# Early-fusion transformer layer on one core: the second normalisation of the shared remaining rows is made by ScalarE instead of GpSimd

## Chip, cores and metric

One core of one Trainium2 chip runs the whole kernel in one launch. The metric is device time in microseconds (us) from the first to the last instruction of a run and what lies around them; lower is better. Engines are called TensorE (PE, its weight loads PEld), VectorE (DVE), ScalarE (ACT), GpSimd (POOL) and SyncE (SP, which issues the DMAs).

## What is computed

For 64 images: each 3x224x224 image is cut into 196 patches of 16x16, embedded to 256 features, a bias and positions added, and 77 text rows are put behind them, which gives 273 rows of 256 per image. Then:

```python
h = concatenate([tokens(x), txt], axis=1)              # (64, 273, 256)
a = layernorm(h)                                       # eps 1e-5, no weights
q, k, v = a @ Wq.T, a @ Wk.T, a @ Wv.T
y = softmax(q @ k.T) @ v + a
h = h + y / norm(y)
b = layernorm(h)                                       # the second normalisation
out = h + (silu(b @ wg.T) * (b @ wu.T)) @ wd.T         # hidden size 768, int weights / 127
```

A layernorm here is one multiply and one add per element once the row's mean and variance are known: `b = h * rstd + shift` with `shift = -mean * rstd`, both one number per row.

## The kernel before

**Tiling.** The 273 rows of an image are two full tiles of 128 rows (T = 2, called MAIN) and 17 remaining rows (REM). The remaining rows of four images, a quad, share one tile of 68 rows (RROWS), so they are handled once per quad: there are 16 quads. Tiles with `_rem` in their names are these. h after attention is `h_mid` in the profile (in the code `h2` for the two full tiles and `h2_rem` for the shared one); its normalised form is `z_norm` (`z`) and `z_norm_rem` (`z_rem`).

**Staging.** The work is a software pipeline of slots, one per image, written out by hand for each engine: `odd_slot` and `even_slot` exist once per engine, and `each_slot` puts them in order. Four slots (one quad) form the body of a hardware loop of 14 rounds; three slots stand before it, and the slots of the last quad and the end of the one before it stand behind it in straight code. A slot does the attention of image n and the feed-forward of image m = n - 1. The normalised rows of image n are thus made at the end of slot n and used at the start of slot n + 1. For a slot with `last_j` (the fourth image of a quad, always an odd slot) this includes the shared 68 rows; the even slot behind it has `m_last` set and runs its feed-forward on 324 columns (256 + 68) instead of 256. Behind the last slot (END) follows a tail that has only the feed-forward of the last image.

**Order around the change, by engine.** Each engine runs its instructions strictly in the written order, and semaphores (`wait_ge`) tie them together.

- VectorE, end of an odd slot: `h2_statistics` (L1332) makes mean and variance of the two tiles and, with `last_j`, of the shared tile.
- GpSimd: `inverse_std_and_shift(1, ...)` (L464) makes `rstd` and `shift` of all tiles at once, the last of its four small operations (L479) raising `shifted[1]`; then `normalise_z` (L495) for t = 0 and 1; then, with `last_j`, `normalise_z_rem` (L499); then `x_lo` twice (L503) and `x_rem_lo` (L508), which split the next image's x into high and low parts; then the next slot's `copy_rem_probs`.
- TensorE, start of the even slot behind it: `scores(n, 0)`, `scores(n, 1)`, then `transpose_z` (L679) for f = 0 and 1, `scores(n, 2)`, the transposes of the embedding, and the first feed-forward product (`gate`). `transpose_z` waits for three things before its first transpose.
- ScalarE, end of the odd slot: `projection_hi` twice, `fill_hi(1)`, `x_part`, `x_rem_part`, `fill_hi(2)`. Start of the even slot: `move_pixels(k + 1, 2)` (L1016), a copy of 84x896 pixels, then `tokens_hi` of z for f = 0 and 1 (these are `z_T_hi` in the profile and wait for the transposes), then the exponentials of the three score tiles.
- VectorE, start of the even slot: maxima of score tiles 0 and 1, then the low parts of z (`z_T_lo`), which free TensorE for the embedding's transposes.

The waits of `transpose_z` in the code:

```python
if f == 0:
    pe.wait_ge(normed[1], T * m + T)
    if last:
        pe.wait_ge(normed_rem[1], quad + 1)
pe.wait_ge(tp_split, use - 1)
```

ScalarE writes into `z_rem` earlier in the same slot as well: `squares_rem` (L1046) uses it as a place for squares that nobody reads.

Of the kernel before, what the change touches and what calls it, by code (L numbers as in the profile page):

```python
# [8 lines left out]
ALU = mybir.AluOpType  # L9
ACT = mybir.ActivationFunctionType  # L10
# [7 lines left out]
def fusion_layer(nc, x, txt, w_embed, b_embed, pos_embed, wq, wk, wv, w_gate, w_up, w_down, out):  # L18
# [14 lines left out]
    T = 2  # L33
# [3 lines left out]
    RROWS = QUAD * REM  # L37
# [110 lines left out]
    with ExitStack() as ctx:  # L148
        def sb(name, shape, dt=F32):
            return ctx.enter_context(nc.sbuf_tensor(name, shape, dt))  # L150

        def sem(name):
            return ctx.enter_context(nc.semaphore(name))
# [38 lines left out]
        z_rem = sb("z_norm_rem", [RROWS, dim])  # L192
# [8 lines left out]
        h2_rem = h2_all[0:RROWS, 2 * T]  # L201
# [11 lines left out]
        bias = z[:, 0]  # L213
# [3 lines left out]
        rstd = [sb(f"rstd{i}", [P, T + 1]) for i in range(2)]  # L217
        neg_mean = [sb(f"minus_mean{i}", [P, T + 1]) for i in range(2)]
        shift = [sb(f"minus_mean_rstd{i}", [P, T + 1]) for i in range(2)]
# [50 lines left out]
        shifted = [sem(f"shifted{i}") for i in range(2)]  # L270
        normed = [sem(f"normed{i}") for i in range(2)]
        normed_rem = [sem(f"normed_rem{i}") for i in range(2)]
# [164 lines left out]
        def _(pool):  # L437
# [18 lines left out]
            def copy_rem_probs(n):  # L456
                pool.wait_ge(exped, (T + 1) * n + T + 1)
                pool.sem_inc(pool_passed, 1)
                nc.gpsimd.tensor_copy(
                    probs[:, :, MAIN + REM_PAD:P_WIDE].rearrange("p t (c r) -> p t c r", r=REM_PAD)[:, :, :, 0:REM],  # L460
                    probs[:, :, MAIN:tokens].unsqueeze(2).to_broadcast([P, T + 1, COPIES - 1, REM])
                    ).then_inc(copied, 1)
# [21 lines left out]
            def normalise_x(par, t):  # L484
                nc.gpsimd.tensor_scalar(xn[par][:, t, :], h[par][:, t, :], rstd[0][:, t:t + 1],
                                        shift[0][:, t:t + 1], ALU.mult, ALU.add).then_inc(normed[0], 1)

            def normalise_x_rem(uses_before):
                if uses_before is not None:
                    pool.wait_ge(transposed, uses_before)  # L490
                    pool.sem_inc(pool_passed, 1)
                nc.gpsimd.tensor_scalar(xn_next[:, :], h_next[:, :], rstd[0][0:RROWS, T:T + 1],
                                        shift[0][0:RROWS, T:T + 1], ALU.mult, ALU.add).then_inc(normed_rem[0], 1)
# [2 lines left out]
                nc.gpsimd.tensor_scalar(z[:, t, :], h2[par][:, t, :], rstd[1][:, t:t + 1],  # L496
                                        shift[1][:, t:t + 1], ALU.mult, ALU.add).then_inc(normed[1], 1)

            def normalise_z_rem():  # L499
                nc.gpsimd.tensor_scalar(z_rem[:, :], h2_rem, rstd[1][0:RROWS, T:T + 1],  # L500
                                        shift[1][0:RROWS, T:T + 1], ALU.mult, ALU.add).then_inc(normed_rem[1], 1)

            def x_lo(n, par, t):  # L503
                pool.wait_ge(x_hi, T * n + t + 1)
                nc.gpsimd.tensor_tensor(xs[1][:, t, :], xn[par][:, t, :], xs[0][:, t, :].bitcast(F32),
                                        ALU.subtract).then_inc(x_split, 1)
# [6 lines left out]
            def gather_x_rem(j, quad):  # L513
                pool.wait_ge(x_rem_T_lo, DC * quad + DC)
                pool.sem_inc(pool_passed, 1)
                nc.gpsimd.tensor_copy(x_both[:, :, :, MAIN:tokens],
                                      x_rem_T[:, :, :, REM * j:REM * (j + 1)].bitcast(F32)).then_inc(x_rem_T_set, 1)

            def gather_u_rem(n, j):
                pool.wait_ge(u_split, DC * n + DC)  # L520
                pool.sem_inc(pool_passed, 1)
                nc.gpsimd.tensor_copy(u_rem[:, :, :, REM * j:REM * (j + 1)], uT[:, :, :, MAIN:tokens].bitcast(F32)
                                      ).then_inc(u_rem_set, 1)
# [9 lines left out]
            def hid_lo(m, m_par, c, ff_cols):  # L533
                pool.wait_ge(hid_hi, HC * m + c + 1)
                nc.gpsimd.tensor_tensor(hidT[1][:, c, 0:ff_cols], hid[HID(m_par, c)][:, 0:ff_cols],  # L535
                                        hidT[0][:, c, 0:ff_cols].bitcast(F32), ALU.subtract).then_inc(hid_split, 1)
# [9 lines left out]
            def odd_slot(s):  # L546
                n, m = s.n, s.m

                def low(c):
                    if s.ff:  # L550
                        hid_lo(m, s.m_par, c, s.ff_cols)

                copy_rem_probs(n)
                if s.ahead and not s.last_j:
                    gather_x_rem(s.next_j, s.next_quad)
                low(0)
                if s.ahead:
                    inverse_std_and_shift(0, n + 1, s.last_j, s.quad + 1)
                    for t in range(T):
                        normalise_x(s.m_par, t)  # L560
                    if s.last_j:
                        normalise_x_rem(s.start)
                low(1)
                low(2)
                gather_u_rem(n, s.j)
                inverse_norm(n, s.last_j, s.quad)
                low(3)
                low(4)
                low(5)
                inverse_std_and_shift(1, n, s.last_j, s.quad)  # L570
                for t in range(T):
                    normalise_z(s.par, t)
                if s.last_j:
                    normalise_z_rem()
                if s.ahead:
                    for t in range(T):
                        x_lo(n + 1, s.m_par, t)
                    if s.last_j:
                        x_rem_lo(s.quad + 1)
# [410 lines left out]
        def _(act):  # L990
# [12 lines left out]
            def fill_hi(j, use, bank):  # L1003
                hi_part(fill_view(patT[0], j), fill_bank(bank, j), transposed, use + 1, tp_hi)
# [41 lines left out]
            def squares_rem(quad):  # L1046
                act.wait_ge(y_rem_done, quad + 1)
                nc.scalar.activation(z_rem[:, :], y_rem, ACT.Square, accum_out=ssq[0:RROWS, T:T + 1]
                                     ).then_inc(squared_rem, 1)

            def x_part(n, par, t):
                if t == 0:
                    if above_zero(DC * n):
                        act.wait_ge(weighted, DC * n)
                hi_part(xs[0][:, t, :], xn[par][:, t, :], normed[0], T * n + t + 1, x_hi)
# [52 lines left out]
            def odd_slot(s):  # L1108
                n, m, k = s.n, s.m, s.k

                def tanhs(c):
                    if s.ff:
                        tanh(m, c, s.ff_cols)

                def high(c):
                    if s.ff:
                        hidden_hi(m, s.m_par, c, s.ff_cols)

                for f in range(DC):
                    tokens_hi(zT[0], f, s.ff_cols, s.use(f"z{f}"), s.bank(f"z{f}"))  # L1120
                for t in range(T + 1):
                    exponentials(n, t)
                tanhs(0)
                probs_hi(0, s.use("probs0"), s.bank("probs0"))
                probs_hi(1, s.use("probs1"), s.bank("probs1"))
                tanhs(1)
                high(0)
                if s.ahead:
                    embedding_out(1, k)
                probs_hi(2, s.use("probs2"), s.bank("probs2"))  # L1130
                tanhs(2)
                high(1)
                if s.refill:
                    move_pixels(k + 1, 0)
                weighed_hi(n, 0)
                if s.refill:
                    move_pixels(k + 1, 1)
                weighed_hi(n, 1)
                tanhs(3)
                high(2)  # L1140
                if s.refill:
                    fill_hi(0, s.use("fill0"), s.bank("fill0"))
                squares(n, 0)
                high(3)
                squares(n, 1)
                tanhs(4)
                if s.ahead:
                    for f in range(DC):
                        x_tokens_hi(f, s.next_j, s.use(f"x{f}"), s.bank(f"x{f}"))
                if s.last_j:  # L1150
                    squares_rem(s.quad)
                tanhs(5)
                high(4)
                high(5)
                if s.ahead:
                    x_part(n + 1, s.m_par, 0)
                    projection_hi(n + 1, 0)
                    projection_hi(n + 1, 1)
                if s.refill:
                    fill_hi(1, s.use("fill1"), s.bank("fill1"))  # L1160
                if s.ahead:
                    x_part(n + 1, s.m_par, 1)
                    if s.last_j:
                        x_rem_part(s.quad + 1)
                if s.refill:
                    fill_hi(2, s.use("fill2"), s.bank("fill2"))

            def even_slot(s):
                n, m, k = s.n, s.m, s.k
# [423 lines left out]
```

## Time and profile before

| | |
|---|---|
| Median of three runs | 1647.8 us (1646.36 to 1647.81) |
| The profiled execution | 1647.89 us, its span 1646.1 us |
| Mean granted TensorE clock | 0.986 of full speed |
| Busy share of the span: TensorE, its weight loads | 94%, 92% |
| VectorE, ScalarE, GpSimd | 70%, 57%, 49% |
| Instructions of the normalisation of the shared rows | 16 on GpSimd, 556 ns each |

The span is the time from the first to the last instruction that the profile records; the execution's own time is 1.8 us longer. Busy shares are averages over very different stretches, so they say which engine is nearly full (TensorE), not what ends a wait. In a quad of 97.8 us TensorE is busy for 95.0 us.

### The profile page before, as it was taken

How to read it: one execution, taken by the hardware profiler on the slowest of the kernel's cores; microseconds unless marked ns; L12 is line 12 of the kernel's file. 1: busy time of each engine (PE TensorE's matmuls, PEld its weight loads, DVE VectorE, ACT ScalarE, POOL GpSimd, SP SyncE). 2: the span in 40 equal slices, each digit the busy share in tenths (PEclk: the TensorE clock that was granted, in tenths of full speed). 3: DMA queues.
4: the chain of work that ended last, by engine and by line, in shares of the span. 5: the costliest groups of instructions: out<-in, count | busy, mean ns of one | idle time of the engine just before them, and what ended most of it. 6: DMA issues, size and time to landing. Idle time of an engine off the chain costs nothing.

```text
span 1646.1 us, 40257 instructions
## 1 busy us (share of the span) xinstructions
PE 1553.8 (94%) x11985; PEld 1508.5 (92%) x11985; DVE 1153.8 (70%) x3047; ACT 945.8 (57%) x2717; POOL 814.3 (49%) x1588
## 2 busy tenths in 40 slices
PE   5699999999999999999999999999999999999996
PEld 4599999999999999999999999999999999999986
DVE  3576777777677777676777676777767777777663
ACT  3465565666556566565656556566555656656552
POOL 1254545554545554455464454555454455445453
PEclk9799999999999999999999999999999999999997
DMA  5110212111021211112111011211112121111000
GB/s 165 44 45 21 55 40 59 47 46 39 22 58 47 57 43 44 29 40 59 47 48 50 20 48 46 59 48 45 36 25 59 47 56 44 42 31 41 29 18 15
DMA packets 44159, 74.78 MB, mean 45 GB/s; under 512 B 7060, under 2 KB 41176, under 8 KB 41432
## 3 DMA queue, kind: packets, MB, share of 16 engines
q1 hardware_dynamic: 44120, 74.28, 17.1%
q8 instruction: 21, 0.34, 0.1%
q14 instruction: 18, 0.15, 0.0%
HBM read 47.85 MB, written 17.89 MB: 40 GB/s over the span
## 4 chain that ended last, share of the span: by engine, by line
PE 74%; DVE 8%; issue 8%; POOL 7%; ACT 2%; DMA 1%; POOLq 0%; DVEq 0%; SPq 0%; ACTq 0%
PE attention L618 12%; PE attention L619 11%; PE attention L620 11%; PE feed_forward L756 10%; PE feed_forward L757 9%; PE transposing L623 8%; PE feed_forward L788 5%; PE feed_forward L791 5%; PE transposing L642 3%; POOL rstd L475 2%; DVE bn L1306 1%; POOL hid_T_lo L535 1%; POOL one_over_norm L531 1%; DVE patches_T_lo L1236 1%; DVE feed_forward_parts L1356 1%
## 5 line engine op out<-in xcount | busy, mean ns | idle before, releaser
L535 POOL TENSOR_TENSOR hid_T_lo<-feed_forward_parts,hid_T_hi 128x256 fp32r<-128x256 f32 (+1 forms) x384 | 306.4, 808 | 99.6 <-ACT hid_T_hi L993 99.6
L788 PE MATMUL feed_forward<-w_down_T_hi,hid_T_hi 128*128 128x256 f32 (+1 forms) x864 | 216.8, 290 | 14.7 <-POOL hid_T_lo L535 14.7
L1356 DVE TENSOR_TENSOR feed_forward_parts<-feed_forward_parts,feed_forward 128x256 f32<-128x256 f32 (+1 forms) x384 | 165.1, 430 | 93.4 <-PE feed_forward L757 80.2
L756 PE MATMUL feed_forward<-z_T_hi,w_up_T_hi 128*128 128x256 f32 (+1 forms) x768 | 225.8, 312 | 1.5 <-DVE feed_forward_parts L1348 0.9
L1348 DVE SCALAR_TENSOR_TENSOR feed_forward_parts<-feed_forward_parts,feed_forward 128x256 f32<-128x256 f32 (+1 forms) x384 | 167.1, 435 | 85.3 <-ACT feed_forward_parts L1070 81.3
L756 PE MATMUL feed_forward<-z_T_hi,w_gate_T_hi 128*128 128x256 f32 (+1 forms) x768 | 218.5, 303 | 1.1 <-DVE z_T_lo L1236 1.1
L470 POOL TENSOR_TENSOR minus_mean<-mean_var,minus_one 128x2 f32<-128x2 f32 (+1 forms) x128 | 25.1, 196 | 379.5 <-DVE mean_var L1316 249.1
L993 ACT ACTIVATE hid_T_hi<-feed_forward_parts 128x256 fp32r<-128x256 f32 (+1 forms) x384 | 164.5, 428 | 83.7 <-DVE feed_forward_parts L1356 83.5
L791 PE MATMUL feed_forward<-w_down_T_hi,hid_T_lo 128*128 128x256 f32 (+1 forms) x864 | 211.8, 284 | 0.0
L757 PE MATMUL feed_forward<-z_T_lo,w_up_T_hi 128*128 128x256 f32 (+1 forms) x768 | 208.1, 290 | 0.0
L757 PE MATMUL feed_forward<-z_T_lo,w_gate_T_hi 128*128 128x256 f32 (+1 forms) x768 | 207.8, 289 | 0.0
L1070 ACT ACTIVATE feed_forward_parts<-feed_forward 128x256 f32<-128x256 f32 (+1 forms) x384 | 150.4, 392 | 57.5 <-PE feed_forward L757 53.2
L788 PEld LDWEIGHTS feed_forward<-w_down_T_hi,hid_T_hi 128*128 128x128 f32 (+1 forms) x864 | 160.6, 186 | 18.9 <-POOL hid_T_lo L535 18.8
L993 ACT ACTIVATE z_T_hi<-transposing 128x256 fp32r<-128x256 f32 (+1 forms) x128 | 44.3, 396 | 221.0 <-PE transposing L623 220.9
L791 PEld LDWEIGHTS feed_forward<-w_down_T_hi,hid_T_lo 128*128 128x128 f32 (+1 forms) x864 | 160.2, 185 | 0.0
L756 PEld LDWEIGHTS feed_forward<-z_T_hi,w_up_T_hi 128*128 128x128 f32 x768 | 145.7, 190 | 5.6 <-DVE feed_forward_parts L1348 5.5
L756 PEld LDWEIGHTS feed_forward<-z_T_hi,w_gate_T_hi 128*128 128x128 f32 x768 | 145.6, 190 | 1.5 <-DVE z_T_lo L1236 1.4
L757 PEld LDWEIGHTS feed_forward<-z_T_lo,w_up_T_hi 128*128 128x128 f32 x768 | 146.3, 191 | 0.0
L757 PEld LDWEIGHTS feed_forward<-z_T_lo,w_gate_T_hi 128*128 128x128 f32 x768 | 145.8, 190 | 0.0
L618 PE MATMUL attention<-patches_T_hi,w_embed_hi 128*128 128x392 f32 x384 | 136.9, 356 | 1.2 <-DVE patches_T_lo L1236 1.2
L619 PE MATMUL attention<-patches_T_hi,w_embed_lo 128*128 128x392 f32 x384 | 132.0, 344 | 0.0
L620 PE MATMUL attention<-patches_T_lo,w_embed_hi 128*128 128x392 f32 x384 | 131.3, 342 | 0.0
(153 smaller groups left out, 4819.9 us busy)
## 6 DMA issues: line engine op xcount, KB each, us to landing
raw_pixels<-in_x SPq DMA_DIRECT2D x32, 1176.0 KB
out_h<-result SPq DMA_DIRECT2D x64, 256.0 KB, 2.1
x_rem_stacked<-x_split_rem_hi SPq DMA_DIRECT2D x128, 32.0 KB, 1.9
h<-in_txt SPq DMA_DIRECT2D x64, 60.0 KB, 1.7
x_rem_stacked<-x_split_rem_lo SPq DMA_DIRECT2D x64, 32.0 KB, 2.3
h_rem_next<-in_txt SPq DMA_DIRECT2D x64, 17.0 KB
result<-x_norm_rem_next SPq DMA_DIRECT2D x16, 68.0 KB
h_rem<-h_rem_next SPq DMA_DIRECT2D x16, 68.0 KB
```

Source lines behind the costliest of these rows:

```text
L535: nc.gpsimd.tensor_tensor(hidT[1][:, c, 0:ff_cols], hid[HID(m_par, c)][:, 0:ff_cols], hidT[0][:, c, 0:ff_cols].bitcast(F32), ALU.subtract) ...
L618: nc.tensor.matmul(dst, left[0], right[0], start=start, stop=False)
L619: nc.tensor.matmul(dst, left[1], right[0], start=False, stop=False)
L620: return nc.tensor.matmul(dst, left[0], right[1], start=False, stop=stop)
L756: nc.tensor.matmul(dst, weights[0], right[0], start=start, stop=False)
L757: return nc.tensor.matmul(dst, weights[0], right[1], start=False, stop=stop)
L788: nc.tensor.matmul(dst, hi, wdT[0][:, c, :], start=c == 0, stop=False)
L791: done = nc.tensor.matmul(dst, lo, wdT[0][:, c, :], start=False, stop=c == HC - 1)
L993: nc.scalar.activation(dst, src, ACT.Copy).then_inc(signal, 1)
L1070: nc.scalar.activation(th[c % 2][:, 0:ff_cols], fb[(2 * c) % 3][:, 0:ff_cols], ACT.Tanh, scale=0.5 * INT_SCALE).then_inc(tanh_done, 1)
L1348: nc.vector.scalar_tensor_tensor(ga[c % 2][:, 0:ff_cols], th[c % 2][:, 0:ff_cols], 1.0, fb[(2 * c) % 3][:, 0:ff_cols], ALU.add, ALU.mult). ...
L1356: nc.vector.tensor_tensor(hid[HID(m_par, c)][:, 0:ff_cols], ga[c % 2][:, 0:ff_cols], fb[(2 * c + 1) % 3][:, 0:ff_cols], ALU.mult).then_inc ...
```

## The change

The GpSimd function `normalise_z_rem` and its call are taken away. ScalarE gets a function of the same name: one activation with the function Identity, whose scale is the row's `rstd` and whose bias is the row's `shift`, writing the same tile and raising the same semaphore. It waits for `shifted[1]` and stands at the very end of ScalarE's odd slot, behind `fill_hi(2)`.

```diff
@@ GpSimd
-            def normalise_z_rem():
-                nc.gpsimd.tensor_scalar(z_rem[:, :], h2_rem, rstd[1][0:RROWS, T:T + 1],
-                                        shift[1][0:RROWS, T:T + 1], ALU.mult, ALU.add).then_inc(normed_rem[1], 1)
...
                 for t in range(T):
                     normalise_z(s.par, t)
-                if s.last_j:
-                    normalise_z_rem()
                 if s.ahead:
                     for t in range(T):
                         x_lo(n + 1, s.m_par, t)
@@ ScalarE
+            def normalise_z_rem(n):
+                act.wait_ge(shifted[1], n + 1)
+                nc.scalar.activation(z_rem[:, :], h2_rem, ACT.Identity, bias=shift[1][0:RROWS, T:T + 1],
+                                     scale=rstd[1][0:RROWS, T:T + 1]).then_inc(normed_rem[1], 1)
...
                 if s.refill:
                     fill_hi(2, s.use("fill2"), s.bank("fill2"))
+                if s.last_j:
+                    normalise_z_rem(n)
```

## Rows read from the trace of the kernel before

**Rows 1.** The profile's page: span, TensorE, and the chain that ended last.

```profile
span 1646.1 us, 40257 instructions
...
PE 74%; DVE 8%; issue 8%; POOL 7%; ACT 2%; DMA 1%; POOLq 0%; DVEq 0%; SPq 0%; ACTq 0%
```

**Rows 2.** TensorE's waits, whole run: total us, times, longest.

```profile
PE transposing L623 <- POOL z_norm_rem L500: 10.4, 14, 0.8
...
PE transposing L623 <- POOL z_norm L496: 2.1, 2, 1.5
```

**Rows 3.** The chain of waits in order of time: start, us, what.

```profile
740.35 0.21 POOL minus_mean_rstd L479
...
741.31 0.56 POOL z_norm L496
741.87 0.54 POOL z_norm_rem L500
742.41 0.23 issue
742.64 0.78 PE transposing L623 x6
```

**Rows 4.** Timeline, TensorE, same hand-over: start, us, engine, line, operation.

```profile
741.60 0.28 PE L620 MATMUL attention<-x_T,xw_T_hi 128*128 128x274 f32 x1
742.64 0.43 PE L623 MATMUL transposing<-identity,z_norm 128*128 128x128 f32 x2 [0.75 <-POOL z_norm_rem L500]
```

**Rows 5.** The instructions of line L500, whole run: ns shortest, median, longest.

```profile
L500 POOL TENSOR_SCALAR z_norm_rem<-h_mid,rstd,minus_mean_rstd x16: 555/555/557, 154.7 to 1618.3; 68x256 f32<-68x256 f32 x16
```

**Rows 6.** Timeline, a GpSimd result and TensorE's start behind it.

```profile
737.10 1.00 POOL L535 TENSOR_TENSOR hid_T_lo<-feed_forward_parts,hid_T_hi 128x256 fp32r<-128x256 f32 x1 [0.26 <-ACT hid_T_hi L993]
...
738.15 0.39 PE L788 MATMUL feed_forward<-w_down_T_hi,hid_T_hi 128*128 128x256 f32 x1 [0.71 <-POOL hid_T_lo L535]
```

**Rows 7.** Timeline of the last two of the sixteen hand-overs.

```profile
1524.36 0.56 POOL L500 TENSOR_SCALAR z_norm_rem<-h_mid,rstd,minus_mean_rstd 68x256 f32<-68x256 f32 x1
...
1525.01 0.41 PE L623 MATMUL transposing<-identity,z_norm 128*128 128x128 f32 x2 [0.64 <-POOL z_norm L496]
...
1618.29 0.56 POOL L500 TENSOR_SCALAR z_norm_rem<-h_mid,rstd,minus_mean_rstd 68x256 f32<-68x256 f32 x1
...
1618.95 0.66 PE L623 MATMUL transposing<-identity,z_norm 128*128 128x128 f32 x2 [1.48 <-POOL z_norm L496]
```

**Rows 8.** Timeline, ScalarE around the place of the new instruction.

```profile
739.18 0.94 ACT L1020 ACTIVATE patch_pixels<-raw_pixels 84x896 f32<-84x896 f32 x1
743.17 0.78 ACT L993 ACTIVATE z_T_hi<-transposing 128x324 fp32r<-128x324 f32 x2 [3.05 <-PE transposing L623]
743.83 0.50 ACT L1034 ACTIVATE probs<-attention,minus_max 128x273 f32<-128x273 f32 x1
```

**Rows 9.** ScalarE's groups by form: busy us, mean ns, idle before.

```profile
L1034 ACT ACTIVATE probs<-attention,minus_max 128x273 f32<-128x273 f32 x128 | 62.5, 496 | 14.5 <-DVE minus_max L1264 14.5
L993 ACT ACTIVATE probs_x_T<-attention 128x273 fp32r<-128x273 f32 x128 | 50.8, 397 | 27.5 <-PE attention L734 27.5
...
L1048 ACT ACTIVATE z_norm_rem<-h_mid 68x256 f32<-68x256 f32 x16 | 6.7, 418 | 22.8 <-DVE h_mid L1291 22.8
...
L1020 ACT ACT_TABLE_LOAD x1 | 1.3, 1283 | 0.7 <-PEq L1580 0.7
```

**Rows 10.** Timeline, VectorE and weight loads behind the transposes of z.

```profile
743.65 0.90 DVE L1236 TENSOR_TENSOR z_T_lo<-transposing,z_T_hi 128x324 fp32r<-128x324 f32 x2 [1.28 <-ACT z_T_hi L993]
...
744.20 0.39 PEld L623 LDWEIGHTS transposing<-identity,embedding_T 128*128 128x128 f32 x4 [0.18 <-DVE z_T_lo L1236]
```

**Rows 11.** Timeline, SyncE's issue of the pixels' transfer and ScalarE's first use of it.

```profile
750.68 0.34 SPq L410 DMA_DIRECT2D raw_pixels<-in_x  x1
...
776.63 0.94 ACT L1020 ACTIVATE patch_pixels<-raw_pixels 84x896 f32<-84x896 f32 x1
```

**Rows 12.** ScalarE's waits for the pixels' transfer, whole run.

```profile
ACT patch_pixels L1020 <- DMA raw_pixels<-in_x: 6.9, 1, 6.9
```

## The prediction

> **What bounds the kernel now.** Begin with the page [rows 1]: the span is 1646.1 us, and TensorE holds 74% of the chain that ended last. GpSimd holds 7% of it, so this engine, though half idle, sometimes decides. Next, TensorE's waits [rows 2]: 14 times it waited for the instruction that the change moves, 10.4 us in all, 0.74 us each. There are 16 hand-overs, one per quad; the other two are put down to z_norm, which is looked at below.
>
> Then the chain in order of time at one of the fourteen [rows 3]. GpSimd finishes the shift at 740.35 + 0.21 = 740.56, the second z_norm tile at 741.31 + 0.56 = 741.87, z_norm_rem at 742.41, and TensorE starts 0.23 us later, at 742.64. TensorE's own row [rows 4] shows that its last score product started at 741.60 and ended at 741.88: it has nothing to do for 0.75 us. So z_norm_rem, third in GpSimd's queue, is the last to arrive at a wait that ends TensorE's idleness. It takes 0.555 us in all 16 cases [rows 5], of which 0.54 us lies behind z_norm.
>
> **What the change removes.** One GpSimd instruction per quad, 0.54 us on the path. What is late next is the second z_norm tile at 741.87, just before TensorE is free. How soon does TensorE start behind it? The trace has no such case inside the loop, so I bound it. The shortest release of TensorE by GpSimd nearby is 0.05 us (737.10 + 1.00 to 738.15 [rows 6]); the one of this wait is 0.23 us [rows 3], with the wait for z_norm_rem and its tests behind. If the order of the tests is unlucky, another 0.18 us (their difference) comes on top: 0.41. So TensorE starts between 741.92 and 742.28, a gain of 0.36 to 0.72 us. I take 0.14 us, between the two measured releases, since the wait keeps three conditions but its last one changes: start at 742.01, **gain 0.63 us**. In the fourteen loop cases: 14 x 0.63 = 8.8 us.
>
> The last two [rows 7] lie behind the loop. There z_norm_rem ends at 1524.92 and 1618.85, and TensorE starts at 1525.01 and 1618.95, 0.09 and 0.10 us later, though the profile names z_norm. I read them as waits for z_norm_rem too, since z_norm had ended over 0.6 us before: 0.54 us each, 1.1 us. The other end of the bound is nothing.
>
> **What the change adds.** One activation of 68x256 on ScalarE per quad, behind a wait. ScalarE has finished its odd slot by 739.18, when the pixel copy starts, ends that at 740.12 and then idles until z_T_hi at 743.17, 3.05 us [rows 8]. With the change it stops at the new wait first, until the shift is there: 740.56 plus a release of 0.05 to 0.23 us, so 740.61 to 740.79. Duration: the nearest row is the Square of the same shape, 0.418 us; Exp with one per-row operand takes 0.496 against 0.397 us of a plain copy of the same width, 0.10 us more [rows 9], and two such operands give 0.62 us at most. I take 0.55. It ends between 741.03 and 741.41, at least 0.46 us ahead of z_norm: it is covered, and by the time TensorE looks, that semaphore has long been raised.
>
> Queued behind the new instruction is the pixel copy of the next slot, moved from 739.18 to about 741.3. It takes 0.94 us and ends between 741.97 and 742.35. Behind it stands z_T_hi, which must now be ready earlier: today 0.53 us behind TensorE's start, so at 742.54. The copy is out of the way by 0.19 us in the worst combination of durations. Nobody needs these pixels soon: ScalarE's use of the next transfer is at 776.63, and SyncE's issue of it, at 750.68, waits for a later pixel copy [rows 11]. Without that cover each 0.1 us of lateness would take 0.1 us from the gain.
>
> The other GpSimd work behind (the splits of x) comes 0.54 us earlier, and with it SyncE's transfers of them; nothing is moved on SyncE's queue. VectorE idles 1.28 us before z_T_lo, and z_T_lo releases TensorE's next transposes after 0.18 us of idle weight loads [rows 10]: this chain hangs on the transposes of z and moves with them. No other engine has work here that is not behind them, so I see nothing to eat the 0.63 us later in the quad.
>
> **Sum.** 8.8 + 1.1 = 9.9 us. The profiled execution took 1647.9 us, span 1646.1 and 1.8 around it; 1647.9 - 9.9 = 1638.0. The median of the runs shown is 1647.8, practically the same execution time, so I predict **1637.9 us**. The bounds of the gain: 14 x 0.36 = 5.0 us, and 14 x 0.72 + 1.1 = 11.2 us.
>
> **Rivals.**
>
> *The wait goes over to ScalarE.* Identity and pixel copy now stand between the shift and z_T_hi, with little slack. From 742.54 on, lateness eats the gain; it is gone when they end at 743.17, 0.82 us behind my latest estimate of 742.35. If Identity took twice the bound, 1.23 us, they would end at 740.79 + 1.23 + 0.94 = 742.96, leaving 0.21 us: 15 x 0.21 + 0.5 = 3.7 us, 1644.1 us. For it: the trace has no activation with two per-row operands. Against: no row of this size is near 1.2 us. 6%.
>
> *The quad's time is set elsewhere*, by the transfer of pixels above all, and TensorE waits later instead. Then nothing changes: 1647.8 us. Against: issue at 750.68, use at 776.63 [rows 11], and one wait for this transfer in the whole run, at its start [rows 12]. Other hidden slack counts here too. 5%.
>
> *A table load, the slower side.* The trace has one load of ScalarE's tables, 1.283 us, for Exp, Tanh, Square and the plain copies [rows 9]. If Identity needed other tables, each quad would have two more: one ahead of Identity, in the idle time before the shift, and one ahead of the exponentials, which start at 743.83 right behind z_T_hi [rows 8] with no idle time. The second puts 1.28 us on the path of the scores, the change saves 0.63: 0.65 us worse in 15 quads, 1647.8 + 9.8 = 1657.6 us. It turns from gain to loss when more than 0.63 us of the loads is exposed. For it: no Identity runs in this kernel yet. Against: four functions share one load already. 5%.
>
> The Trainium skill, page "ScalarE: Activation LUTs", section "Table sets: the hidden batching unit", says that cheap functions such as copy and identity are in every set, so that Identity would load nothing. It speaks against this rival; the one load in the trace agrees as far as plain copies go, and for Identity no run here shows it yet.
> The Trainium skill, page "ScalarE: Activation LUTs", section "What ACT_TABLE_LOAD costs", gives a switch the load and a drain of about 1380 ns. Its load agrees with the 1283 ns of the row; no run here shows the drain. By it the rival would cost 2.66 - 0.63, some 2.0 us in each of 15 quads, an estimate of 1678 us.
>
> **How the numbers follow.** The forecast has 84%, the rivals 6, 5 and 5. A measurement of this kernel can tell about 0.2%, 3.3 us: below 1644.5 is faster, above 1651.1 slower. The forecast lies wholly below 1644.5; half of the first rival does too: 87% faster. The other half, the second rival and a little of the third make 8% the same, and 5% are slower. Range: the smallest gain, 5.0 us, gives 1642.8 us; the largest, 11.2 us, gives 1636.6. The three runs before differ by 1.4 us, so I go down to 1635.6 and up to 1643.0, which leaves out the three rivals and little more.
>
> **What would show it.** In the changed profile: TensorE's wait for z_norm_rem gone, in its place one for z_norm of 0.1 to 0.4 us in each loop quad; an Identity of 0.42 to 0.62 us on ScalarE ending before 741.9 in the time of this quad; z_T_hi starting 0.53 us behind TensorE's transposes as today, not behind the pixel copy; one table load in all; each quad about 0.6 us shorter. Wrong if TensorE's idle time before these transposes stays near 0.75 us, if z_T_hi starts late, or if the freed time turns up in another wait of the quad.

## Result, and the profile after

The changed kernel takes 1638.24 us (median of 6 runs, 1634.85 to 1640.90), the kernel before 1648.13 us (6 runs, 1646.36 to 1649.51). The ratio is 0.993, with a 95% interval of 0.9917 to 0.9943: 0.7% faster. The profiled execution took 1637.39 us, its span is 1635.6 us, 10.5 us less than before.

First the hand-over in TensorE's timeline of the changed kernel (start, us, engine, line, operation), the answer to [rows 4]:

```profile
738.85 0.28 PE L614 MATMUL attention<-x_T,xw_T_hi 128*128 128x274 f32 x1
739.24 0.43 PE L617 MATMUL transposing<-identity,z_norm 128*128 128x128 f32 x2
```

From the start of the last score product to the first transpose it is 0.39 us now; before, 742.64 - 741.60 = 1.04 us. That is 0.65 us of gain in one hand-over. The waits of TensorE have no row for z_norm_rem any more, and the one for z_norm is small (waits, total, times, longest), against [rows 2]:

```profile
PE transposing L617 <- POOL z_norm L496: 0.9, 1, 0.9
```

Next GpSimd's timeline at the same hand-over. The shift, the two tiles, and then at once the splits of x:

```profile
737.60 0.20 POOL L479 TENSOR_TENSOR minus_mean_rstd<-minus_mean,rstd 128x3 f32<-128x3 f32 x1
738.01 1.10 POOL L496 TENSOR_SCALAR z_norm<-h_mid,rstd,minus_mean_rstd 128x256 f32<-128x256 f32 x2 [0.21 <-POOL minus_mean_rstd L479]
739.07 1.42 POOL L501 TENSOR_TENSOR x_split_lo<-x_norm,x_split_hi 128x256 fp32r<-128x256 f32 x2
```

The two tiles end at 738.01 + 1.10 = 739.11, and TensorE starts 0.13 us later. In [rows 3] it started 0.23 us behind z_norm_rem.

ScalarE's timeline, the answer to [rows 8], shows what the new instruction displaces:

```profile
737.83 0.60 ACT L1047 ACTIVATE z_norm_rem<-h_mid,minus_mean_rstd,rstd 68x256 f32<-68x256 f32 x1 [1.28 <-POOL minus_mean_rstd L479]
738.33 0.94 ACT L1014 ACTIVATE patch_pixels<-raw_pixels 84x896 f32<-84x896 f32 x1
739.77 0.78 ACT L987 ACTIVATE z_T_hi<-transposing 128x324 fp32r<-128x324 f32 x2 [0.50 <-PE transposing L617]
```

The Identity starts 0.03 us behind the shift, after 1.28 us of waiting, and ends at 738.43, 0.68 us ahead of z_norm. The pixel copy follows and ends at 739.27; z_T_hi starts at 739.77, which is 0.53 us behind TensorE as before. The idle time in front of it has shrunk from 3.05 to 0.50 us: that is what is left of the cover. VectorE's chain hangs on the transposes as before (timeline, VectorE and weight loads, against [rows 10]):

```profile
740.24 0.90 DVE L1237 TENSOR_TENSOR z_T_lo<-transposing,z_T_hi 128x324 fp32r<-128x324 f32 x2 [0.63 <-ACT z_T_hi L987]
...
740.79 0.39 PEld L617 LDWEIGHTS transposing<-identity,embedding_T 128*128 128x128 f32 x4 [0.18 <-DVE z_T_lo L1237]
```

The same 0.18 us of idle weight loads stands ahead of the embedding's transposes, 1.55 us behind the transposes of z, where it was 1.56. Nothing was given back here. ScalarE's groups by form show one table load in the whole run (count, busy us, mean ns):

```profile
L1047 ACT ACTIVATE z_norm_rem<-h_mid,minus_mean_rstd,rstd 68x256 f32<-68x256 f32 x16 | 9.6, 602 | 22.9 <-POOL minus_mean_rstd L479 22.9
...
L1014 ACT ACT_TABLE_LOAD x1 | 1.3, 1283 | 0.7 <-PEq L1581 0.7
```

**Where the 10.5 us of the two profiles lie.** The weight loads of the transposes of z_norm_rem, from the first quad to the fifteenth (number, ns, first and last start), serve as a ruler. The kernel before:

```profile
L623 PEld LDWEIGHTS transposing<-identity,z_norm_rem x30: 137/139/140, 155.6 to 1525.4; 68*128 68x128 f32 x30
```

The changed kernel:

```profile
L617 PEld LDWEIGHTS transposing<-identity,z_norm_rem x30: 137/139/141, 156.1 to 1516.9; 68*128 68x128 f32 x30
```

The last one in these rows is the second of its quad, 0.28 us behind the first, so a quad takes (1525.4 - 155.6 - 0.28) / 14 = 97.82 us before and (1516.9 - 156.1 - 0.28) / 14 = 97.18 after: 0.64 us less, 9.0 us over 14 quads. The first of these transposes comes 0.5 us later in the second profile, although one hand-over lies ahead of it: the start of that execution took over 1 us more. From 1525.4 to the last one, at 1619.7 before, it is 94.3 us, after it 93.7, and behind it 26.4 and 25.0 us. So 10.5 = -0.5 + 9.0 + 0.6 + 1.4. The last term is not the change's doing: of the runs below, spare GpSimd instruction behind has the changed hand-over and needs 26.4 us there as well, and shared rows first on GpSimd has the old one and needs 24.5. The busy times in stretches, near the end of the span, give the granted clock, the third number from the right. The kernel before, and then the changed kernel:

```profile
1630.00:1646.10 16.10, 8.55 (x48) 7.62 (x48) 3.50 (x7) 2.08 (x5) 2.63 (x3) 0.82 0.06 21
```

```profile
1620.00:1635.60 15.60, 7.61 (x52) 6.42 (x50) 4.07 (x8) 2.49 (x7) 3.49 (x4) 0.99 0.06 21
```

The mean clock of the last 16 us was 0.82 of 2.4 GHz in the first and 0.99 in the second. Start and end vary like this from trace to trace: over all the kernels below, the first of these transposes comes at 154.9 to 158.6 us and the stretch behind the last takes 24.5 to 26.5, while the quads of the changed kernel, taken twice, differ by 0.04 us. The experiments are therefore read by the quad's length as well.

### The profile page after: what moved, and what is told of

Read it like the earlier page. It is cut to its first block, busy times and chain, and to the rows that moved or that the text cites. A ratio compares the mean times of both kernels' runs of the same rounds, so it can differ in the third digit from the quotient of the medians.

```text
span 1635.6 us, 40257 instructions
## 1 busy us (share of the span) xinstructions
PE 1552.8 (95%) x11985; PEld 1507.7 (92%) x11985; DVE 1153.8 (71%) x3047; ACT 955.7 (58%) x2733; POOL 805.7 (49%) x1572
## 4 chain that ended last, share of the span: by engine, by line
PE 78%; issue 7%; DVE 6%; POOL 5%; ACT 3%; DMA 1%; POOLq 0%; DVEq 0%; SPq 0%; ACTq 0%
PE attention L612 12%; PE attention L613 11%; PE attention L614 11%; PE feed_forward L750 10%; PE feed_forward L751 9%; PE transposing L617 8%; PE feed_forward L782 6%; PE feed_forward L785 6%; PE transposing L636 3%; POOL hid_T_lo L531 2%; POOL rstd L475 1%; POOL one_over_norm L527 1%; DVE patches_T_lo L1237 1%; DVE feed_forward_parts L1357 1%; ACT patch_pixels L1014 1%
```

## The experiments

**Theory 1.** What counts is how many GpSimd instructions stand between the shift and the last tile that TensorE waits for; the added work on ScalarE is covered. **Rival 2.** The gain comes from GpSimd being relieved in general, so that the splits of x and what follows are early. **Rival 3.** ScalarE is on the path already, and part of a larger gain is lost to it. The table gathers what was measured (ratio of the runs to the kernel before, its 95% interval, and the length of a quad by the ruler above, from one profile each; the changed kernel's two profiles differ by 0.04 us). Each ratio is taken to runs of the kernel before that were made beside it; beside the later runs its median was 1648.8 to 1649.3 us, not 1648.1:

| Run | Median us | Ratio (95%) | Quad us |
|---|---|---|---|
| before | 1648.1 | | 97.82 |
| the change | 1638.2 | 0.9930 (0.9917 to 0.9943) | 97.18 |
| the change again | 1637.8 | 0.9932 (0.9915 to 0.9949) | 97.14 |
| shared rows first on GpSimd | 1647.0 | 0.9986 (0.9973 to 0.9999) | 97.67 |
| spare GpSimd instruction behind | 1639.7 | 0.9952 (0.9934 to 0.9970) | 97.21 |
| spare GpSimd instruction ahead | 1646.9 | 0.9985 (0.9976 to 0.9995) | 97.73 |
| one more on ScalarE | 1639.5 | 0.9939 (0.9926 to 0.9953) | 97.21 |
| three more on ScalarE | 1651.0 | 1.0014 (1.0004 to 1.0023) | 98.05 |
| pixel copy first | 1638.9 | 0.9932 (0.9917 to 0.9947) | 97.20 |
| pixel copy first, three more | 1639.6 | 0.9933 (0.9919 to 0.9946) | 97.21 |
| a full tile on ScalarE too | 1636.6 | 0.9927 (0.9907 to 0.9948) | 97.09 |
| the same, pixel copy behind | 1635.5 | 0.9920 (0.9901 to 0.9938) | 97.07 |
| Identity without scale (one run) | 1640.3 | | 97.20 |
| plain copy (one run) | 1635.7 | | 97.17 |

**The change again.** No edit; it is the yardstick beside the next three.

> The changed kernel once more, beside the next three. Every theory: about 0.994 of the kernel before, TensorE idle about 0.4 us between its last score product and the transposes of z, 16 Identity instructions of 0.60 us.

It came out at 0.9932, with a quad of 97.14 us. From the start of TensorE's last score product to the first transpose it is 0.36 us (0.39 in the first profile). About 0.28 of it is that product itself, so the expectation's "idle about 0.4 us" took the distance of the starts for idle time.

**Shared rows first on GpSimd**, an edit of the kernel before:

```diff
-                for t in range(T):
-                    normalise_z(s.par, t)
                 if s.last_j:
                     normalise_z_rem()
+                for t in range(T):
+                    normalise_z(s.par, t)
```

> The kernel before, with the shared rows normalised ahead of the two full tiles on GpSimd instead of behind them. Theory 1 (what counts is how many GpSimd instructions stand between the shift and the last tile that TensorE waits for, three as before): about the time of the kernel before, 1646 to 1648 us, since TensorE now waits for the second z_norm, with the shorter release of 0.12 us instead of 0.23, 14 x 0.1 = 1.5 us at best. Rival (only the extra wait for the shared tile costs, or its being last): about 1638 us.

It stays near the kernel before: 0.9986, and the quad is 0.15 us shorter. TensorE's waits and the timelines of GpSimd and TensorE:

```profile
PE transposing L623 <- POOL z_norm L496: 10.7, 16, 1.6
```

```profile
741.92 1.09 POOL L496 TENSOR_SCALAR z_norm<-h_mid,rstd,minus_mean_rstd 128x256 f32<-128x256 f32 x2
```

```profile
743.14 0.43 PE L623 MATMUL transposing<-identity,z_norm 128*128 128x128 f32 x2 [0.61 <-POOL z_norm L496]
```

The wait has changed its name and kept most of its size: 0.61 us at this hand-over, against 0.75. TensorE starts 0.13 us behind z_norm (741.92 + 1.09 = 743.01), 0.10 us quicker than behind z_norm_rem in the kernel before. It is the number of instructions that makes the wait; which of them is last moves it by about 0.1 us.

**A spare GpSimd instruction**, behind the tiles or ahead of them, in the changed kernel:

```diff
+            def spare_op():
+                nc.gpsimd.tensor_scalar(spare[:, :], h2_rem, rstd[1][0:RROWS, T:T + 1],
+                                        shift[1][0:RROWS, T:T + 1], ALU.mult, ALU.add)
...
+                if s.last_j:          # ahead
+                    spare_op()
                 for t in range(T):
                     normalise_z(s.par, t)
+                if s.last_j:          # behind
+                    spare_op()
```

> The changed kernel, with a spare GpSimd instruction of the same kind and size put where the old one stood, behind the two tiles; nobody waits for it. It adds 0.54 us to the splits of x and to all that GpSimd does later. Theory 1: the time of the changed kernel, about 1638 us. Rival 2 (the gain comes from GpSimd being relieved, so that the splits of x and their transfers are early): the time of the kernel before, about 1648 us.

> The changed kernel, with the same spare GpSimd instruction ahead of the two tiles. Theory 1: each hand-over is 0.54 us later, 15 or 16 times, 8.6 us: about 1647 us, TensorE idle about 0.93 us before the transposes. Rival 2: the same as with the spare instruction behind the tiles, so the two runs are alike.

Behind the tiles it costs next to nothing: the quad is 97.21 us. Its median is 1.9 us over that of the change again, and by the two intervals, which overlap, this can't be told from nothing; nor can the 0.03 to 0.07 us of its quad over the changed kernel's two. Ahead of the tiles it costs 0.55 us per quad and takes most of the gain back, 0.9985. GpSimd does the same work in both. The timelines of the second one:

```profile
742.31 0.56 POOL L501 TENSOR_SCALAR spare<-h_mid,rstd,minus_mean_rstd 68x256 f32<-68x256 f32 x1 [0.21 <-POOL minus_mean_rstd L480]
742.85 1.10 POOL L497 TENSOR_SCALAR z_norm<-h_mid,rstd,minus_mean_rstd 128x256 f32<-128x256 f32 x2
```

```profile
744.08 0.43 PE L624 MATMUL transposing<-identity,z_norm 128*128 128x128 f32 x2 [0.64 <-POOL z_norm L497]
```

Rival 2 falls: an early split of x is worth at most some 0.07 us per quad.

**More instructions on ScalarE**, one or three, behind the new one:

```diff
                                      scale=rstd[1][0:RROWS, T:T + 1]).then_inc(normed_rem[1], 1)
+                for i in range(3):
+                    nc.scalar.activation(spare[:, i, :], h2_rem, ACT.Identity, bias=shift[1][0:RROWS, T:T + 1],
+                                         scale=rstd[1][0:RROWS, T:T + 1])
```

> The changed kernel, with one more Identity of the same size on ScalarE behind the new one, into a tile that nobody reads. In the changed profile the next pixel copy ends 0.50 us ahead of z_T_hi, and an Identity holds ScalarE for 0.50 us. Theory 1: still covered, about 1638 us, z_T_hi without idle time ahead of it. Rival 3 (ScalarE is already on the path): 15 x 0.5 = 7.5 us slower, about 1646 us.

> The same with three more Identities: 1.5 us of ScalarE, of which 0.5 us is covered. Theory 1: z_T_hi is 1.0 us late in 15 quads, 15 us slower than the changed kernel: about 1653 us, slower than the kernel before. Rival (lateness of z_T_hi is made up for later in the slot): about 1638 us.

One more is covered: the quad is 97.21 us, and z_T_hi still starts 0.53 us behind TensorE (739.91 to 740.44), as ScalarE comes from the pixel copy without idle time. Three more make the kernel 0.14% slower than the one before, with a quad 0.87 us longer than the changed kernel's. With three more, ScalarE's timeline, TensorE's start and its waits:

```profile
742.40 0.60 ACT L1048 ACTIVATE z_norm_rem<-h_mid,minus_mean_rstd,rstd 68x256 f32<-68x256 f32 x1 [1.27 <-POOL minus_mean_rstd L480]
742.91 1.57 ACT L1051 ACTIVATE spare<-h_mid,minus_mean_rstd,rstd 68x256 f32<-68x256 f32 x3
744.39 0.93 ACT L1015 ACTIVATE patch_pixels<-raw_pixels 84x896 f32<-84x896 f32 x1
...
745.23 0.74 ACT L988 ACTIVATE z_T_hi<-transposing 128x324 fp32r<-128x324 f32 x2
```

```profile
743.82 0.43 PE L618 MATMUL transposing<-identity,z_norm 128*128 128x128 f32 x2
```

```profile
PE transposing L618 <- DVE z_T_lo L1241: 12.5, 15, 1.0
```

TensorE began the transposes at 743.82, so z_T_hi was due at 744.35 and is 0.88 us late; the quad grew by 0.87. The slack is 1.5 - 0.9 = 0.6 us, and beyond it nothing is made up for later. I had expected z_T_hi to be 1.0 us late. I had left out that these instructions overlap a little at their ends: starts of the spare ones lie 0.49 us apart, and the copy's successor starts 0.84 us behind it, not 0.93.

**Pixel copy first.** The Identity moves from the end of the odd slot to behind the first pixel copy of the even one:

```diff
-                if s.last_j:
+                if s.kind == END:
                     normalise_z_rem(n)
...
                 if s.refill:
                     move_pixels(k + 1, 2)
+                if s.m_last:
+                    normalise_z_rem(m)
```

> The changed kernel, with the Identity moved behind the next slot's first pixel copy, which then runs in ScalarE's idle time ahead of the shift. Theory 1: the time of the changed kernel, about 1638 us, with 1.4 us of idle time ahead of z_T_hi instead of 0.5. Rival 3 (the displaced pixel copy costs something): some us faster.

> The previous kernel with three more Identities behind the one that matters. They end about when z_T_hi is due. Theory 1: about 1638 to 1640 us, while the same three instructions behind the displaced pixel copy make it 1653. Rival (the instructions themselves disturb GpSimd or VectorE, wherever they stand): about 1653 us here too.

The first makes 97.20 us, the same as the change, with 1.34 us of idle time ahead of z_T_hi: the displaced copy costs nothing at the change's own length. The second makes 97.21 us, where the same three spare instructions behind the displaced copy made 98.05. So it is the order in ScalarE's queue that decides, and rival 3 falls too. ScalarE's timeline of the second:

```profile
740.47 0.60 ACT L1048 ACTIVATE z_norm_rem<-h_mid,minus_mean_rstd,rstd 68x256 f32<-68x256 f32 x1 [0.46 <-POOL minus_mean_rstd L480]
740.98 1.57 ACT L1051 ACTIVATE spare<-h_mid,minus_mean_rstd,rstd 68x256 f32<-68x256 f32 x3
742.46 0.74 ACT L988 ACTIVATE z_T_hi<-transposing 128x324 fp32r<-128x324 f32 x2
```

**A full tile on ScalarE too**, on top of pixel copy first, and then with the pixel copy behind as in the change:

```diff
-                for t in range(T):
+                for t in range(1 if s.last_j else T):
                     normalise_z(s.par, t)
...
                 act.wait_ge(shifted[1], n + 1)
+                nc.scalar.activation(z[:, 1, :], h2[1][:, 1, :], ACT.Identity, bias=shift[1][:, 1:2],
+                                     scale=rstd[1][:, 1:2]).then_inc(normed[1], 1)
```

> A try at a better version: pixel copy first, then ScalarE makes the second full tile and the shared rows, GpSimd only the first tile, in the slots with shared rows. In the changed profile the shift is there at 737.80, ScalarE would end both at 738.93, TensorE's last score product starts at 738.85. Theory 1: TensorE starts the transposes at about 739.05 instead of 739.24, 0.19 us sooner in each quad, quad 97.0 us instead of 97.2, the whole about 1635 us. Rival (TensorE cannot start sooner for a reason other than z): quad stays at 97.2 us.

> The same, but with both Identity instructions ahead of the pixel copy, as the change has its one. The pixel copy then ends at about 739.77, while z_T_hi would be due at 739.58. Theory 1: the 0.19 us is lost again to ScalarE, quad about 97.2 us, about 1638 us. Rival (order on ScalarE does not matter): as the run before, 1635 us.

The quad of the first run is 97.09 us, 0.05 to 0.09 less than the changed kernel's two and not 0.19. Its timelines, ScalarE and TensorE:

```profile
738.12 0.59 ACT L1049 ACTIVATE z_norm_rem<-h_mid,minus_mean_rstd,rstd 68x256 f32<-68x256 f32 x1
```

```profile
738.64 0.28 PE L614 MATMUL attention<-x_T,xw_T_hi 128*128 128x274 f32 x1
738.95 0.43 PE L617 MATMUL transposing<-identity,z_norm 128*128 128x128 f32 x2
```

z_norm_rem is the last to arrive again, at 738.71, and the release takes 0.24 us again instead of 0.13: this is what ate the rest. The second run missed its expectation altogether: its quad is 97.07 us. Its timeline:

```profile
740.58 0.93 ACT L1014 ACTIVATE patch_pixels<-raw_pixels 84x896 f32<-84x896 f32 x1
740.91 0.43 PE L617 MATMUL transposing<-identity,z_norm 128*128 128x128 f32 x2
741.44 0.78 ACT L987 ACTIVATE z_T_hi<-transposing 128x324 fp32r<-128x324 f32 x2
```

z_T_hi starts 0.53 us behind TensorE, just as the pixel copy lets it; I had summed durations where starts lie 0.1 us closer. Neither can be told from the change by its runs, since the intervals overlap. By the quads they would be worth some 0.7 to 1.7 us over 15 quads. They are no version to rely on: the second has no slack left at z_T_hi.

**The price of the operands**, one run each: the Identity without its scale, as in this diff, and a plain copy (ACT.Copy with neither operand) in its place. Both leave out a part of the normalisation:

```diff
-                nc.scalar.activation(z_rem[:, :], h2_rem, ACT.Identity, bias=shift[1][0:RROWS, T:T + 1],
-                                     scale=rstd[1][0:RROWS, T:T + 1]).then_inc(normed_rem[1], 1)
+                nc.scalar.activation(z_rem[:, :], h2_rem, ACT.Identity, bias=shift[1][0:RROWS, T:T + 1]
+                                     ).then_inc(normed_rem[1], 1)
```

> The Identity of the changed kernel without its scale per row; the shared rows are thus only shifted, not scaled, ahead of the feed-forward. Its duration: 0.50 to 0.52 us if each operand per row costs 0.09 to 0.10 us, 0.60 us if Identity costs this by itself. The time as the changed kernel's.

> A plain copy in the place of the Identity, so the shared rows go into the feed-forward without the second normalisation. Duration 0.42 us if the operands make the difference. The time as the changed kernel's, since the instruction is covered at either length.

ScalarE's instructions of that line (ns shortest, median, longest), in the one and in the other:

```profile
L1047 ACT ACTIVATE z_norm_rem<-h_mid,minus_mean_rstd x16: 508/510/511, 155.7 to 1609.6; 68x256 f32<-68x256 f32 x16
```

```profile
L1047 ACT ACTIVATE z_norm_rem<-h_mid x16: 416/417/418, 153.5 to 1606.9; 68x256 f32<-68x256 f32 x16
```

0.417, 0.510 and 0.602 us: the first operand per row, together with going from copy to Identity, costs 0.093 us and the second operand 0.092. If both operands cost the same, nothing is left for Identity as such. The quads, 97.20 and 97.17 us, do not see it. The Trainium skill, page "ScalarE: Activation LUTs", section "What ACT_TABLE_LOAD costs", gives about 93 ns for each such operand and the same for the overlap of activations that follow each other. The first agrees with these 93 and 92 ns; the second is near, with 602 ns of duration and starts 0.49 to 0.51 us apart, an overlap of some 0.09 to 0.11 us.

## Why the prediction was right, point by point

1. *z_norm_rem is last at TensorE's wait, and 0.54 us of it is on the path.* Shown by moving one GpSimd instruction of this size: ahead of the tiles 0.55 us per quad, behind them 0.03 to 0.07 us, within the spread of the ruler.
2. *TensorE starts 0.14 us behind z_norm, gain 0.63 us.* Measured 0.13 us and 0.65 us. The release does depend on who comes last, as the bounds allowed. The 0.14 was a pick between bounds of 0.05 and 0.41 us, and that it came so near is luck. The order of the tests, which the prediction feared, turned out to help (see the last section).
3. *The last two hand-overs gain 0.54 us each, although the profile named z_norm.* At the fifteenth, TensorE's last score product and its first transpose start 0.92 us apart before (1524.09 and 1525.01) and 0.34 after (1516.08 and 1516.42): 0.58 us. The stretch from the fifteenth to the sixteenth got 0.6 us shorter (94.3 to 93.7), and TensorE started 0.06 us behind the last z_norm, as these rows of the changed kernel's tail show. The reading of [rows 7] was right.

```profile
1608.66 1.10 POOL L496 TENSOR_SCALAR z_norm<-h_mid,rstd,minus_mean_rstd 128x256 f32<-128x256 f32 x2 [0.51 <-POOL minus_mean_rstd L479]
...
1609.82 0.69 PE L617 MATMUL transposing<-identity,z_norm 128*128 128x128 f32 x2 [0.89 <-POOL z_norm L496]
```

GpSimd idles 0.51 us there ahead of z_norm, where it was 0.21, but nothing is lost by it. The kernel before idled ahead of the shift instead:

```profile
1616.80 0.20 POOL L479 TENSOR_TENSOR minus_mean_rstd<-minus_mean,rstd 128x3 f32<-128x3 f32 x1 [0.44 <-POOL rstd L475]
```

From the end of rstd to the start of z_norm it is 0.85 us in both (1616.36 to 1617.21, and 1607.81 to 1608.66). The pause stands one instruction later; why is open.

4. *The Identity takes 0.55 us, 0.62 at most, and is covered.* It takes 0.602 us and is covered. Its start was outside my bounds: 0.03 us behind the shift, not 0.05 to 0.23. It did no harm, being early.
5. *The pixel copy is out of the way in time, by 0.19 us at worst.* 0.50 us of idle time was left, and the runs with spare instructions put the limit at about 0.6 us. The forecast's 0.19 was not quite its worst case: with TensorE's earliest start, 741.92, z_T_hi is due at 742.45, and 0.10 us is left.
6. *No table load.* One in all, so the rival on the slower side was out. This also bears out what the Trainium skill, page "ScalarE: Activation LUTs", section "Table sets: the hidden batching unit", says of identity, that it is in every set; the price of a switch did not come up.
7. *A new wait for z_norm of 0.1 to 0.4 us in TensorE's list.* The idle time is there, 739.24 - 739.13 = 0.11 us, but the list has no row for it in the loop. This sign was a poor one; the distance of the starts shows it.
8. *The sum, 9.9 us.* The ruler gave 9.0 us over 14 quads, the first hand-over 0.65 (1.02 to 0.37 us between the starts) and the last about 0.6: 10.3 us. The medians differ by 9.9. That this is the forecast to the tenth is luck, since the runs of one kernel spread by more; the change again, beside its own runs of the kernel before, gave 1648.84 - 1637.78 = 11.1 us.

## What to carry to other kernels

Where three small instructions of one engine stand behind a common input and one wait needs all of them, giving one to an engine that idles at that moment is worth its full duration, however idle the first engine is on average, as long as the waiting engine has nothing else to do in that time. Look at what is queued behind the instruction on its new engine, and put it behind short work that is ready, not ahead of it: the order cost nothing at 0.5 us and everything at 2 us. When runs of a kernel spread by more than the effect, measure the period of its loop between two like instructions in the profile.

## What the hardware did unexpectedly

The release of TensorE by a wait with three conditions depended on which came last: 0.23 us and 0.24 us when it was the shared tile, whether GpSimd or ScalarE made it (the kernel before, a full tile on ScalarE too), and 0.13 us when it was the full tiles (the change, shared rows first, spare instruction ahead: 743.95 to 744.08). Behind the loop, where the waits are for constants, it was 0.05 to 0.10 us.

The traces also show why. Among the small instructions of TensorE's queue (PEldq, which are not counted as busy), one of line L683 waits for the semaphore that the shared tile raises, and one of L684 for the semaphore that the full tiles raise; in the changed kernel their lines are L677 and L678. Number, ns, first and last start at this hand-over, in the kernel before:

```profile
L683 PEldq EVENT_SEMAPHORE  x1: 51/51/51, 742.4 to 742.4; - x1
L684 PEldq ALU_OP  x2: 32/32/32, 742.6 to 742.7; - x2
```

In the changed kernel:

```profile
L677 PEldq EVENT_SEMAPHORE  x1: 51/51/51, 738.5 to 738.5; - x1
L678 PEldq ALU_OP  x2: 32/32/32, 739.1 to 739.3; - x2
```

So TensorE tests the shared tile first, although `transpose_z` writes its wait behind the other. Before, the shared tile is ready at 742.41, and the two instructions and the first weight load start at 742.44, 742.55 and 742.63. After, L677 is through at 738.52, long before the full tiles are ready at 739.11, and only L678 at 739.15 and the weight load at 739.23 stand behind them. The one instruction more makes the 0.11 us. With a full tile on ScalarE too the longer form is back: 738.75, 738.86 and 738.94, behind a tile that is ready at 738.71.
